# A weight check ended by a counting product, and late key loads tied to a step's row maxima

## The edit

The check's end: VectorE compares the largest difference of each partition with zero, giving a column of zeros and ones; TensorE multiplies that column with itself, which counts the partitions that lost something; VectorE compares the count with 0.5 and writes the flag. GpSimd's maximum is gone. The semaphore `flag` is replaced by that of the product's PSUM bank. The key loads: `loadk(c)` for c of 2 and 3 also waits until the row maxima of step 4 (c - 1) have landed, and the planner knows of both.

```diff
-              "lowmax": lambda: [(DVE, 150, [... lowpart ...]), (GPS, 2500, [(DVE, key)])],
-              "lowflag": lambda: [(DVE, 150, [(GPS, ("lowmax",))])],
+              "lowmax": lambda: [(DVE, 350, [... lowpart ...]), (PE, 200, [(DVE, key)])],
+              "lowflag": lambda: [(DVE, 150, [(PE, ("lowmax",))], 0, [("lowmax", 0)])],
...
     if stage == "loadk":
         c, = a
-        return [(SPQ, LOADS * 450, [(SPQ, ("rsplit", c, 1)), ("phase", 0 if c < NC // 2 else 1)], 10000)]
+        landed = [(GPS, ("rows", NG * (c - 1)))] if c >= 2 else []
+        return [(SPQ, LOADS * 450, [(SPQ, ("rsplit", c, 1)), ("phase", 0 if c < NC // 2 else 1), *landed], 10000)]
...
             def loadk(c):
                 e.wait_ge(sem["phase"], 4 if c < NC // 2 else 8)
                 e.wait_ge(sem[f"kparts{c}"], 16 * PARTS)
+                if c >= 2:
+                    s = NG * (c - 1)
+                    e.wait_ge(sem[f"mrows{s % QS}"], 16 * MR * (s // QS + 1))
...
-            def lowmax_all():                       # GpSimd
-                e.wait_ge(sem["lowtop"], 1)
-                e.partition_all_reduce(lowall[:], lowtop[:], P, bass.bass_isa.ReduceOp.max).then_inc(sem["lowall"], 1)
...
             def lowmax_all():                       # VectorE
                 e.wait_ge(sem["lowred"], NFC)
                 e.tensor_reduce(lowtop[:], lowmax[:], AX.X, ALU.max).then_inc(sem["lowtop"], 1)
+                e.wait_ge(sem["lowtop"], 1)
+                e.tensor_scalar(lowall[:], lowtop[:], 0.0, None, ALU.is_gt).then_inc(sem["lowall"], 1)

             def lowflag():                          # VectorE
-                e.wait_ge(sem["lowall"], 1)
-                e.tensor_scalar(flag[:], lowall[:], 0.0, None, ALU.is_gt).then_inc(sem["flag"], 1)
+                b, f = place["lowmax", 0]
+                e.wait_ge(filled[b], f + 1)
+                e.tensor_scalar(flag[0:1, :], psum[0:1, b, 0:1], 0.5, None, ALU.is_gt).then_inc(read[b], 1)
...
+            def lowmax():                           # TensorE
+                b, f = place["lowmax", 0]
+                e.wait_ge(read[b], f)
+                e.wait_ge(sem["lowall"], 1)
+                e.matmul(psum[0:1, b, 0:1], lowall[:], lowall[:], start=True, stop=True).then_inc(filled[b], 1)
...
             def phase(n):                           # TensorE
                 e.drain().then_inc(sem["phase"], 1)
                 if n == 0:
-                    e.wait_ge(sem["flag"], 1)
+                    b, f = place["lowmax", 0]
+                    e.wait_ge(read[b], f + 1)
```

More of the change, by code:

```diff
@@ L298, in stage_jobs @@
               "regroup": lambda: [(SPQ, 4500, [(SCA, ("conv_out",))], 2300)],
-              "lowmax": lambda: [(DVE, 150, [(DVE, ("lowpart", n)) for n in range(NFC)]), (GPS, 2500, [(DVE, key)])],
-              "lowflag": lambda: [(DVE, 150, [(GPS, ("lowmax",))])],
+              "lowmax": lambda: [(DVE, 350, [(DVE, ("lowpart", n)) for n in range(NFC)]), (PE, 200, [(DVE, key)])],
+              "lowflag": lambda: [(DVE, 150, [(PE, ("lowmax",))], 0, [("lowmax", 0)])],
               "scales": lambda: [(DVE, 500, [])]}
@@ L464, in check_steps @@
     steps = [[("lowpart", (n,), ()), ("reload", (n,), ())] for n in range(NFC)]
-    return steps + [[("lowmax", (), ())], [("lowflag", (), ())]]
+    return steps + [[("lowmax", (), (ANY,))], [("lowflag", (), ())]]
 def mlp_steps(layer, c, pool, pool_in=ANY):
@@ L650, in build @@
                    "xsum hsum rest1 rests halves moe normed residual ebias ebias_sub decay_exp dt_exp dt_clip rate_exp rates loga_exp neg_decay "
-                   "loga_scaled clipped loga powers decays carry0 carry tanh_z zs scan y2 rounded lowdiff lowred lowtop lowall flag "
+                   "loga_scaled clipped loga powers decays carry0 carry tanh_z zs scan y2 rounded lowdiff lowred lowtop lowall "
                    "scales scales1 in_high tanh keep_high keep_low keepv gelu_high hid_low down rope_sum part0 rest0 part1 parts ones_v "
@@ L990, in _ @@
             does = {"aggr": aggr, "mix": mix, "sum": total, "residual": residual, "skew": skewed_carry, "lowpart": lowpart,
-                    "lowmax": lowmax_all, "phase": phase, "keep": keep, "rsum": rsum, "rest": rest_of, "rsplit": rsplit, "rows": rows_out}
+                    "phase": phase, "keep": keep, "rsum": rsum, "rest": rest_of, "rsplit": rsplit, "rows": rows_out}
             for stage, *args in plan.engines[GPS]:
@@ L1810, in _ @@
             does = {"turn": turn, "logits": logits, "expert": expert, "proj": proj, "zgate": zgate, "rate_clip": rate_clip, "krow": krow_in,
-                    "conv_in": conv_in, "reverse": reverse, "state": state, "toeplitz": toeplitz, "conv_out": conv_out, "mixc": mixc, "gated": gated, "phase": phase,
+                    "conv_in": conv_in, "reverse": reverse, "state": state, "toeplitz": toeplitz, "conv_out": conv_out, "mixc": mixc, "gated": gated, "lowmax": lowmax, "phase": phase,
                     "glu": glu, "hid": hid, "down": down, "out": mlp_out, "proj2": proj2, "val": val, "max": largest, "rows": rows_in,
```

## What the kernel has to compute

```python
def moe(x):                                   # one expert of 8 per token, by the router
    probs = softmax(x @ router_w + router_b)
    y = einsum('th,ehd->ted', x, expert_w) + expert_b
    return probs.max(-1)[:, None] * y[t, probs.argmax(-1)]
...
def mlp(x):                                   # w1, w2, h1, h2, w3 are ternary, with scales
    h = silu(tlin(x, w1, w1_s)) * tlin(x, w2, w2_s)
    h = gelu(tlin(h, h1, h1_s))
    h = gelu(tlin(h, h2, h2_s))
    return tlin(h, w3, w3_s)

def attention(x):
    q, k, v = rope(heads(x @ Wq.T)), rope(heads(x @ Wk.T)), heads(x @ Wv.T)
    p = softmax(where(causal, q @ k.T / sqrt(8), -inf))
    return merge(p @ v) @ Wo.T

x = x + 0.5 * moe(norm(x))
x = x + ssm(norm(x))
x = x + 0.5 * moe(norm(x))
x = x + 0.5 * mlp(x)
x = x + attention(x)
x = x + 0.5 * mlp(x)
```

## The kernel as it stood

| what | before |
|---|---|
| time, median of 3 runs | 921.82 us (920.98 to 922.18) |
| profiled execution: its own time | 921.8 us |
| profiled execution: span in the trace | 920.0 us |
| TensorE products busy | 817.0 us (89%) |
| VectorE busy | 635.5 us (69%) |
| ScalarE busy | 523.4 us (57%) |
| GpSimd busy | 204.9 us (22%) |
| chain that ended last: PE, POOL, DVE, issue, DMA | 74%, 7%, 7%, 5%, 3% |

### One profiled run, no edit

One profiled execution on the slowest core, in us unless ns is written; L12 is line 12 of the kernel. 1 busy time (PEld: TensorE's weight loads), 2 busy tenths in 40 slices (PEclk: granted clock), 3 DMA queues, 4 the chain that ended last, 5 costly groups with the idle time before them and its releaser, 6 DMA issues.

```text
span 920.0 us, 14160 instructions
## 1 busy us (share of the span) xinstructions
PE 817.0 (89%) x4616; PEld 405.4 (44%) x4616; DVE 635.5 (69%) x1489; ACT 523.4 (57%) x1080; POOL 204.9 (22%) x276
## 2 busy tenths in 40 slices
PE   1986689479799898699999999999999998889998
PEld 1542365257567453244333333333333332147776
DVE  4876379374755799388896988899888881027463
ACT  2564225267556353266643666665567677748675
POOL 2799438450343122012000000000000000004030
PEclk9997779789999898599996999999999999989999
DMA  5201310010026113101300000000000000000000
GB/s 187 68 1 58 115 58 13 0 50 2 1 63 162 51 45 72 24 11 42 66 13 13 2 14 14 2 14 15 1 1 1 1 1 2 0 2 2 24 2 24
DMA packets 20548, 28.42 MB, mean 31 GB/s; under 512 B 3753, under 2 KB 14777, under 8 KB 20025
## 3 DMA queue, kind: packets, MB, share of 16 engines
q1 hardware_dynamic: 18578, 26.49, 10.1%
q10 hardware_dynamic: 864, 0.73, 0.2%
q0 software_dynamic: 1024, 0.13, 0.1%
HBM read 19.98 MB, written 4.34 MB: 26 GB/s over the span
## 4 chain that ended last, share of the span: by engine, by line
PE 74%; POOL 7%; DVE 7%; issue 5%; ACT 3%; DMA 3%; SPq 0%; ACTq 0%; DVEq 0%; POOLq 0%
PE psum L1669 17%; PE psum L1780 16%; PE psum L1742 14%; PE psum L1763 13%; ACT prob L1196 2%; DVE mpart L1479 2%; PE psum L1557 2%; PE psum L1726 2%; DMA qs_early<-mrow 2%; PE psum L1765 2%; PE psum L1744 1%; PE psum L1538 1%; POOL rest L915 1%; POOL X L926 1%; POOL normed L935 1%
## 5 line engine op out<-in xcount | busy, mean ns | idle before, releaser
L1196 ACT ACTIVATE prob<-psum 128x512 f32<-128x512 f32 (+3 forms) x640 | 297.5, 536 | 196.6 <-PE psum L1763 107.5
L1479 DVE TENSOR_REDUCE mpart<-psum 128x1 f32<-128x512 f32 (+3 forms) x640 | 351.5, 603 | 69.9 <-PE psum L1742 35.1
L1780 PE MATMUL psum<-prob,vaug 128*9 128x512 f32 (+3 forms) x1280 | 157.4, 545 | 0.2 <-DVE cu L1506 0.2
L1669 PE MATMUL psum<-hidH,fw 128*128 128x512 f32 x288 | 117.3, 407 | 4.1 <-issue 3.6
L1669 PE MATMUL psum<-hidL,fw 128*128 128x512 f32 x288 | 114.1, 396 | 0.0
L1763 PE MATMUL psum<-qs_early,ks_early 74*128 74x512 bf16 (+3 forms) x224 | 79.0, 389 | 12.3 <-DMA qs_early<-mrow 11.1
L1742 PE MATMUL psum<-ks_early,qs_early 72*128 72x512 bf16 (+1 forms) x224 | 82.4, 394 | 6.0 <-DVE mpart L1479 4.2
L1454 DVE TENSOR_TENSOR hidL<-fg,hidH 128x512 fp32r<-128x512 f32 x64 | 44.0, 691 | 61.1 <-ACT hidH L1157 61.1
L1742 PE MATMUL psum<-ks_early,qs_late 72*128 72x512 bf16 (+1 forms) x224 | 76.1, 359 | 0.3 <-DVE mpart L1479 0.3
L1763 PE MATMUL psum<-qs_late,ks_early 74*128 74x512 bf16 (+3 forms) x224 | 70.2, 359 | 3.3 <-ACT prob L1196 2.4
L1557 PE MATMUL psum<-mw,XT 128*128 128x512 f32 x128 | 67.4, 608 | 0.0
(11 more groups left out here) (175 smaller groups left out, 1251.2 us busy)
## 6 DMA issues: line engine op xcount, KB each, us to landing
fraw<-in_mlp_w SPq DMA_DIRECT2D x11, 256.0 KB, 2.8
fw<-fraw SPq DMA_DIRECT2D x11, 256.0 KB, 2.6
qs_early<-part_rows SPq DMA_DIRECT2D x24, 96.0 KB
ks_early<-part_rows SPq DMA_DIRECT2D x6, 384.0 KB
qs_late<-part_rows SPq DMA_DIRECT2D x24, 96.0 KB
ks_late<-part_rows SPq DMA_DIRECT2D x6, 384.0 KB
rope<-in_rope SPq DMA_DIRECT2D x8, 256.0 KB, 4.1
part_rows<-qparts SPq DMA_DIRECT2D x12, 128.0 KB, 2.6
```

The costliest lines, as they stand in the source:

```text
L1196: e.activation(prob[:, slot, lo:CH], psum[:, b, lo:CH], ACT.Exp, scale=SCALE).then_inc(read[b], 1)
L1479: e.tensor_reduce(mpart[:, s % 2, hh, t, k:k + 1], psum[:, b, 0:n], AX.X, ALU.max).then_inc(read[b], 1)
L1669: m = e.matmul(psum[:, b, :], wt, act, start=i == 0, stop=i == n - 1)
L1780: i = e.matmul(psum[32 * hh:32 * hh + DK + 1, b, lo:CH], vaug[:, k, G * g + hh, :], prob[:, slot, lo:CH], start=k == 0, stop=last, skip_gr ...
```

## Forecast, written ahead of the run

TensorE's standstills at the weight check (GpSimd's maximum) and in attention (row maxima behind a key load) were taken as what the change moves: 921.8 - 11.9 - 9.6 - 0.5 = 899.8; forecast 900 us, range 893 to 909.

## Timing with the edit

Change in run time: -2.4%.

| what | before | after |
|---|---|---|
| time, median | 921.4 us, 4 runs (919.75 to 922.18) | 899.0 us, 4 runs (897.79 to 901.0) |
| ratio, 95% interval | | 0.9761 (0.9739 to 0.9784) |
| profiled execution: time, span | 921.8 us, 920.0 us | 901.0 us, 899.2 us |
| ScalarE's first work behind barrier 0 begins | 185.68 us | 172.44 us |
| first MLP product begins | 188.34 us | 175.72 us |

The account below looks back on a forecast made before the run.

Parts of the forecast that it names:

- GpSimd held the barrier, and its two idle times go: At the weight check: GpSimd's idle 5.61 us before its maximum and 6.92 us after hold TensorE; 12.9 us with the instruction.
- About 1 us comes back, because the flag's chain then ends last at the barrier: At the weight check's barrier: product, comparison, register load and turns of 1.94 us end last, returning about 1 us.
- The check's net of 11.9 us: At the weight check: 12.9 us for the maximum with its idle times, less about 1 us, nets 11.9 us.
- The key load held back gives 9.6 us: In attention: row maxima landing in 11.22 us, others 1.60 us; the late key load, held back, takes nothing: 9.6 us.
- 0.5 us from the second late load: In attention, landing of 3.38 us at 481.95 may fall to 1.6; key load issued long before, so 0.5 us counted.
- The way to the other side, query loads held up behind the waiting key load: In-order DMA queue: late query loads cause two 11.22 us-like waits, schedule loses the barrier's gain: 934.6 us; slower 0.04.

## Review

### Why the prediction was right in its time, and which step of it missed

The time: 899.8 us by the sum, 900 us forecast, 899.0 us measured. The main cause of the outcome is GpSimd's special instruction, the maximum over partitions: each time that it ran, GpSimd stood idle 5.6 to 5.9 us ahead of it and 6.8 to 7.1 us behind it, and two plain additions that the barrier waits for stood behind it. With the check changed alone the kernel took 908.94 us, beside 920.17 us of the kernel before on the same chip; with the instruction put back into the changed kernel, its result unused, 913.36 us (a ratio of 0.9914 to the kernel before, where the changed kernel has 0.9761: some 14 us). The second cause is a load of 1.15 MB of keys (three transfers of 384 KB) in front of two writes of 4 KB with the row maxima: with the wait of the key loads alone the kernel took 911.57 us, beside the same 920.17 us (8.6 us, and 9.4 us by its ratio of 0.9898).

**GpSimd held the barrier, and its two idle times go: held.** With the unused maximum put back, the flag was written at 169.9 us and the first MLP product still began only at 189.51 us; without it, at 175.72 us. The Trainium skill, page "GPSIMD Engine Reference", section "2.1 Instruction dispatch", says that the first call to a freshly loaded GpSimd kernel waits about 6 us for its code, with no instruction of that time in the profile. The trace agrees in the length of the wait on the way in (5.61 us on "issue") and shows a like time, 6.92 us, ahead of the next plain addition. It shows no transfer meanwhile (a DMA share of 0.00 over 171.6 to 177.2 and over 177.6 to 184.5 us), so that either time is a load of code is not shown; that both come with the instruction and go with it is.

**About 1 us comes back, because the flag's chain then ends last at the barrier: this step failed.** Comparison, count, flag and register load ran beside GpSimd's additions. The flag was written by 169.29 us, the transposing products that TensorE does behind it were over at 171.16 us, and GpSimd's last addition ended at 172.35 us: its drain still released the barrier, now with no idle time in front. ScalarE's first work behind it came 13.24 us earlier, not 11.9. By 0.47 us of that the profiled run was ahead already at the last addition in front of the instruction's place (begun at 171.17 us before, 170.70 us after); the other 12.77 us are nearly the whole of the instruction with its idle times, 5.61 + 0.38 + 6.92 = 12.91 us.

**The check's net of 11.9 us: met in size, by luck.** The 1 us taken off was wrong, and losses of another kind stood in its place. Of the 13.24 us at the barrier, 12.62 were left at the first MLP product. At the first row maxima of attention the gain was 13.67 us (issued at 305.36 us before, 291.69 us after), and 11.09 us at the second and at step 4's. Between the first two the profiled run took 16.74 us, where that of the kernel before took 14.16 us, with TensorE's granted clock down for longer: 0.82 over 300 to 320 us after, beside 0.98 at the like place before (each row: the stretch and its width, busy time and instructions of PE, its weight loads, DVE, ACT and POOL, granted clock, DMA share, GB/s):

```profile
300.00:320.00 20.00, 19.74 (x148) 9.62 (x140) 13.73 (x45) 8.82 (x24) 2.13 (x3) 0.82 0.10 38
...
313.60:333.00 19.40, 19.11 (x168) 9.44 (x160) 15.36 (x48) 9.27 (x26) 2.68 (x4) 0.98 0.11 38
```

This loss varies from one execution to another and is no fixed price of the change: a second profile of the changed kernel took 15.28 us for the same stretch, the kernel with the wait on the first late keys alone, whose lists are the same up to there, 14.21 and 14.26 us, and the changed kernel with the maximum put back 16.82 us. The kernel with the key loads' wait alone took 14.05 us. What sets it stays open. With the check alone changed the medians gave 11.2 us, and the ratio of 0.9858 gives 13.1 us.

**The key load held back gives 9.6 us: held.** From the issue of step 4's maxima to the first score it took 11.80 us before and 2.22 us after, 9.58 us less. TensorE's idle time ahead of that score, 9.37 us before, is gone. With the check alone changed, and the keys asked for early, the landing was 11.79 us again. In the kernel before the 16 DMA engines were 85% busy at 364 to 366 us and 11% at 372 to 374 us (the rows below), while the maxima landed at 376.5 us: the load's bytes fill most of that wait, but the last 4 us or so of it are not explained by the share.

```profile
364.00:366.00 2.00, 1.69 (x6) 0.40 (x4) 1.96 (x5) 0.00 (x0) 1.05 (x2) 0.50 0.85 156
...
372.00:374.00 2.00, 0.00 (x0) 0.00 (x0) 0.00 (x0) 0.00 (x0) 0.00 (x0) 0.50 0.11 35
```

The Trainium skill, page "DMA: Bandwidth & Descriptors", section "Issuing engines are not separate DMA queues", says that transfers of SyncE and GpSimd run on the same 16 DMA engines and interleave. The trace agrees that a queue of its own on GpSimd did not shield the small write: 11.22 us behind the keys, 1.6 us as the usual landing.

**0.5 us from the second late load: not seen.** The landing of step 8's maxima was to fall from 3.38 us towards 1.6 us. It took 3.41 us in one profile of the changed kernel and 2.56 us in another; with the second load asked for early again it took 3.39 us and the kernel 899.77 us, beside 898.7 us of the changed one on the same chip. A term of 0.5 us is below what these runs resolve.

**The way to the other side, query loads held up behind the waiting key load, did not come.** In the changed kernel no landing of row maxima took over 3.41 us (3.7 us in a second profile), and the gain of 20.67 us at step 4's first score is still 20.8 us at the end. Only the second key load changed its place in SyncE's queue: the planner put it behind two query loads that it would have blocked. What the old place would have cost with the wait was not tried.

### What to carry to other kernels

GpSimd's maximum over partitions is priced with the idle time on both sides of it, and by what stands behind it in GpSimd's list, not by its own duration: 0.38 us of work cost 11 to 14 us here. Whether GpSimd's other special instructions cost the like, no run here shows; the idle times on both sides are what to look for. When a count or a yes-or-no over partitions is enough, a one-column product gives it in 0.19 us, and in 0.67 us from the start of the comparison to the written flag. And a large load that nobody needs yet can be tied to the landing of a small transfer that somebody waits for: here that wait cost nothing that the runs show, with a planner that knew of it and put the second load behind the query loads in its queue.

### What the runs showed of the hardware that was not expected

- GpSimd's idle time on the way back from its maximum over partitions is longer than that on the way in: 6.92, 6.84 and 7.07 us ahead of an addition that it had run many times before, beside 5.61, 5.88 and 5.82 us, in three kernels, and the DMA engines moved nothing meanwhile (share 0.00). For one column of 128 values the way over TensorE took 0.19 us, with 0.15 us of VectorE on either side.
- Cutting the time from the issue of step 4's maxima to the first score from 11.8 to 2.2 us, and with it 9.37 us of TensorE's idle time, gave nothing back of its clock: the granted clock was at 0.50 (1.2 GHz) before the maxima landed in both kernels and averaged 0.68 and 0.69 over the 20 us behind them.
